# Quantised weights prepared first, and the masks of the first cross-attention as two half-width matmuls

### What is the reference?

```
x = x + L0_attn(ln(x))                       # 16 heads, soft-capped scores
x = x + L0_xattn(ln(x), ctx, gate, mask)     # 16 heads of 8, context of 77 rows
x = x + L0_ffn(ln(x))                        # weights and activations quantised to four bits
x = x + L1_attn(ln(x))
x = x + L1_xattn(ln(x), ctx)
x = x + L1_ffn(ln(x))                        # mixture of 8 experts
```

```
logits = einsum('bhqd,bhkd->bhqk', q, k) / sqrt(dh)
logits = logits + ((1.0 - mask) * -1e9)[:, None, :, :]
attn = softmax(logits) * group_prob[:, None, :, :]
```

### What was edited?

In `prepare`, the DMAs of the three matrices and of the constants are issued first and have a semaphore of their own (`q_in`); the other weights follow (`w_in`), and the 16 broadcasts go to ACT's queue behind its 15 small loads (`small_in`). DVE waits for `q_in` alone and quantises first. The steps on block scales run once over the 96 blocks of all three matrices, and the rounding is done with a magic number: ACT writes `abs(a) * GRID` to PSUM, and DVE takes the maximum of that and `GRID`, adds `a` and subtracts again, in two operations. The copies of PE's products come behind. `x` is no longer waited for in `prepare`: the first attention waits for the first piece ahead of its first statistics, and for the other seven ahead of its third group.

```diff
             def statistics(q):
+                if isinstance(q.at, int) and q.at == 1:
+                    dve.wait_ge(core.x_first, 16)
+                if isinstance(q.at, int) and q.at == 1 + 2 * UNIT:
+                    dve.wait_ge(core.x_in, 16 * (core.n_batch // PER_ITER - 1))
...
-            sp.dma_start(const[:], inp["const"]).then_inc(sem["small_in"], 16)
-            for dst, src in loads:
-                sp.dma_start(dst, src).then_inc(sem["small_in"], 16)
+            for dst, src in q_loads:
+                sp.dma_start(dst, src).then_inc(sem["q_in"], 16)
+            for dst, src in w_loads:
+                sp.dma_start(dst, src).then_inc(sem["w_in"], 16)
...
         def _(act):
             act.wait_ge(sem["zero"], 1)
             for dst, src in row_loads:
                 act.dma_start(dst, src).then_inc(sem["raw_in"], 16)
+            for dst, src in loads:
+                act.dma_start(dst, src).then_inc(sem["small_in"], 16)
+            for k in range(3):
+                act.wait_ge(sem["scaled"], k + 1)
+                if GRID_BANK[k] == 3:
+                    act.wait_ge(sem["max_bc"], 1)
+                act.activation(psum[:, GRID_BANK[k], :], qa[:, 4 * k * P:4 * (k + 1) * P], ACT.Abs, scale=GRID).then_inc(sem["grid"], 1)
...
         def _(dve):
+            dve.wait_ge(sem["q_in"], N_Q)
+            link(dve.tensor_reduce(amax[:], groups(qraw[:]), AX_X, ALU.max, apply_absolute_value=True))
+            dve.tensor_reduce(mx[:], by_weight(amax[:]), AX_X, ALU.max).then_inc(sem["max"], 1)
...
+            for k in range(3):
+                a, q, grid = part(qa[:], k), part(wq[:], k), psum[:, GRID_BANK[k], :]
+                dve.wait_ge(sem["grid"], k + 1)
+                dve.wait_ge(sem["scaled"], k + 1)
+                link(dve.scalar_tensor_tensor(out=a, in0=grid, scalar=GRID, in1=a, op0=ALU.max, op1=ALU.add))
+                link(dve.scalar_tensor_tensor(out=q, in0=grid, scalar=GRID, in1=a, op0=ALU.max, op1=ALU.subtract))
+                link(dve.tensor_scalar(q, q, FP4_MAX, -FP4_MAX, ALU.min, ALU.max))
+                dve.tensor_tensor(groups(q), groups(q), bc(sc8[:, k * NG:(k + 1) * NG], 2, 16), ALU.mult).then_inc(sem["wq_ready"], 1)
...
-            for k in range(3):
-                cols = slice(4 * k * P, 4 * (k + 1) * P)
-                quantize(dve, chain, qraw[:, cols], wq[:, cols], 4 * P, gs[:, k:k + 1], t).then_inc(sem["wq_ready"], 1)
-                dve.wait_ge(sem["wq_ready"], k + 1)
-            dve.wait_ge(core.x_in, 16 * (core.n_batch // PER_ITER))
```

```diff
-                sp.dma_start(mask[s][:], rows("mask_BxSxS2_ik1", t)).then_inc(sem[f"mask_in{s}"], 16)
+                for k in range(2):
+                    for half in range(2):
+                        sp.dma_start(mask[s][64 * k:64 * k + 64, half], rows("mask_BxSxS2_ik1", t)[64 * half:64 * half + 64]
+                                     ).then_inc(sem[f"mask_in{s}"], 16)
...
-                for k in range(2):
-                    for g in range(4):
-                        pe.matmul(psum[:, S_BANK + g, 0:W].rearrange("p (j m) -> p j m", m=NCTX), core.far[k][:],
-                                  bc(neg[q.s][:, n, :], 1, J), start=(k == 0), stop=False)
+                for g in range(4):
+                    for k in range(2):
+                        r = slice(64 * k, 64 * k + 64)
+                        pe.matmul(psum[r, S_BANK + g, 0:W].rearrange("p (j m) -> p j m", m=NCTX), core.far[:],
+                                  bc(neg[q.s][:, k, n, :], 1, J), start=True, stop=False)
```

More of the change, by code:

```diff
@@ L404, in segment @@
                 if l:
-                    ln.statistics(dve, l, lambda b: quad_cols(core, l, b))
+                    statistics(l)
                 if c:
@@ L449, in _ @@
             first = Quad(1, 0)
-            ln.statistics(dve, first, lambda b: quad_cols(core, first, b))
+            statistics(first)
             blank(dve, 0, sem["zeros"])
@@ L854, in prepare @@
     core.ones = core.sb("ones", [P, P])
-    core.far = [core.sb(f"far{k}", [P, P], F16) for k in range(2)]
+    core.far = core.sb("far", [P, P // 2], F16)
     core.bo_rows = core.sb("bo_rows", [P, C], BF16)
@@ new lines, in _ @@
+            dve.tensor_scalar(diag[0:3, 0:3], core.ident[0:3, 0:3], mrow[0:3, 0:1], None, ALU.mult).then_inc(sem["diag"], 1)
+            dve.wait_ge(sem["max_bc"], 1)
+            link(dve.reciprocal(gs[:], psum[:, 3, 0:3]))
+            link(dve.tensor_scalar(gs[:], gs[:], FP8_MAX * FP4_MAX, None, ALU.mult))
+            link(dve.scalar_tensor_tensor(out=by_weight(scale[:]), in0=by_weight(amax[:]), scalar=1.0 / FP4_MAX, in1=bc(gs[:], 2, NG),
+                                          op0=ALU.mult, op1=ALU.mult))
@@ new lines, in _ @@
+            link(dve.reciprocal(inv[:], power[:]))
+            link(dve.tensor_tensor(by_weight(inv[:]), by_weight(inv[:]), bc(gs[:], 2, NG), ALU.mult))
+            link(dve.tensor_scalar(inv[:], inv[:], 1.0 + 2.0 ** -23, None, ALU.mult))
+            part = lambda ap, k: ap[:, 4 * k * P:4 * (k + 1) * P]
+            for k in range(3):
+                dve.tensor_tensor(groups(part(qa[:], k)), groups(part(qraw[:], k)), bc(inv[:, k * NG:(k + 1) * NG], 2, 16),
+                                  ALU.mult).then_inc(sem["scaled"], 1)
@@ L1125, in l0_cross @@
         cx, ctxT = pair("ctx", [NCTX, QUAD, C]), sb("ctxT", [P, QUAD * NCTX])
-        gate, mask = pair("gate", [P, QUAD, NCTX]), pair("mask", [P, QUAD, NCTX], I32)
-        neg = pair("neg", [P, QUAD, NCTX], F16)
+        gate, mask = pair("gate", [P, QUAD, NCTX]), pair("mask", [P, 2, QUAD, NCTX], I32)
+        neg = pair("neg", [P, 2, QUAD, NCTX], F16)
         v = pair("v", [P, QUAD * H, VW])
```

143 lines of the change are left out of this document (64 added, 79 removed).

### What did one profiled run look like?

How to read it: one execution, slowest core, us unless ns; L and a number is a source line. 1 busy time by engine, 2 the same in 40 slices (tenths; PEclk the granted TensorE clock), 3 DMA queues, 4 the chain that set the end, 5 groups by cost and what they waited for, 6 DMA issues and landing times. The chain is left out here.

```text
span 2508.3 us, 50896 instructions
## 1 busy us (share of the span) xinstructions
PE 1885.9 (75%) x16165; PEld 1365.9 (54%) x16174; DVE 1762.3 (70%) x4140; ACT 1458.9 (58%) x2564; POOL 1141.6 (46%) x1090
## 2 busy tenths in 40 slices
PE   1677777699999924444556569999858988889888
PEld 1455555476767602222334347777636666666666
DVE  4799996588888679997555548888845555455553
ACT  1588887477777644554222257777725565565654
POOL 1466665488888748876111047888820000000000
PEclk7699998699999955555777779999979999999999
DMA  4000000100000030000000000000000000000000
GB/s 131 1 1 0 0 0 2 27 18 21 17 21 18 4 101 0 0 0 1 0 0 0 0 16 8 5 8 5 1 1 1 9 8 8 0 8 8 8 8 9
DMA packets 54153, 29.90 MB, mean 12 GB/s; under 512 B 18776, under 2 KB 50608, under 8 KB 54064
## 3 DMA queue, kind: packets, MB, share of 16 engines
q1 hardware_dynamic: 53920, 28.75, 4.2%
q10 hardware_dynamic: 144, 0.05, 0.0%
HBM read 24.60 MB, written 4.19 MB: 11 GB/s over the span
## 5 line engine op out<-in xcount | busy, mean ns | idle before, releaser
L3056 DVE SCALAR_TENSOR_TENSOR m_z<-psum,bias_col,m_hb 128x304 f32<-128x304 f32 x256 | 134.4, 532 | 208.1 <-ACT m_hb L2912 199.8
L2912 ACT ACTIVATE m_hb<-psum,bias_col 128x304 f32<-128x304 f32 x256 | 131.0, 512 | 171.6 <-PE psum L2811 171.0
L182 POOL TENSOR_SCALAR mln_ve<-mln_mv 128x4 f32<-128x4 f32 x16 | 4.5, 281 | 490.1 <-DVE mln_mv L149 490.1
L2811 PE MATMUL psum<-m_xt,w_fc 128*128 128x304 f32 x512 | 175.5, 424 | 4.5 <-ACT m_xt L2904 4.5
L1408 POOL TENSOR_TENSOR x_gated<-x_score,x_gate 128x1232 f32<-128x1232 f32 x64 | 166.5, 2601 | 22.0 <-ACT x_score L1343 18.6
L2814 PE MATMUL psum<-m_xt,w_gate 128*128 128x304 f32 x512 | 175.0, 423 | 0.0
L2823 PE MATMUL psum<-m_hid,w_proj 128*128 128x304 f32 x512 | 172.2, 423 | 0.0
L1350 ACT COPY x_pT<-psum 77x512 f32<-77x512 f32 x256 | 136.2, 583 | 57.7 <-PE psum L1221 57.4
L1415 POOL TENSOR_TENSOR x_gated<-x_gated,x_rden 128x1232 f32<-128x1232 f32 x64 | 143.9, 2248 | 44.0 <-DVE x_rden L1494 38.8
L463 POOL TENSOR_SCALAR_AFFINE_SELECT a_prob<-a_prob 128x1024 f32<-128x1024 f32 x128 | 137.7, 1098 | 54.4 <-ACT a_prob L508 53.7
L502 ACT ACTIVATE a_prob<-psum 128x1024 f32<-128x1024 f32 x128 | 129.6, 1029 | 49.7 <-PE psum L612 29.7
(11 more groups left out here) (400 smaller groups left out, 5675.5 us busy)
## 6 DMA issues: line engine op xcount, KB each, us to landing
x_ctx<-in_ctx_dram SPq DMA_DIRECT2D x32, 154.0 KB
x_resident<-in_x_dram SPq DMA_DIRECT2D x8, 512.0 KB, 7.3
out_dram<-x_resident SPq DMA_DIRECT2D x8, 512.0 KB, 3.2
x_mask<-in_mask_BxSxS_ik_dram SPq DMA_DIRECT2D x16, 154.0 KB, 2.9
x_gate<-in_fside_BxSxS_dram SPq DMA_DIRECT2D x16, 154.0 KB, 2.6
w_fc<-in_L_ffn_w_c_fc_dram SPq DMA_DIRECT2D x1, 2048.0 KB, 10.3
w_gate<-in_L_ffn_w_gate_dram SPq DMA_DIRECT2D x1, 2048.0 KB, 15.4
const<-in_const_dram SPq DMA_DIRECT2D x1, 607.0 KB, 3.6
```

The source lines that it names most:

```text
L2811: pe.matmul(psum[:, 2 + k % 2, 0:N * K], core.w_fc[:, e, f * P:(f + 1) * P], rhs, start=True, stop=True).then_inc(sem["h_ps"], PER_STEP)
L2912: act.activation(hb[:, k % 2, :], psum[:, 2 + k % 2, 0:N * K], ACT.Identity, bias=bias[:, fcb + k:fcb + k + 1]).then_inc(sem["h"], PER_STEP)
L3056: dve.scalar_tensor_tensor(out=z[:, k % 2, :], in0=psum[:, 4 + k % 2, 0:N * K], scalar=bias[:, gb + k:gb + k + 1], in1=hb[:, k % 2, :], op ...
```

### How fast was the old version?

| | |
|---|---|
| median of 3 runs | 2510.61 us (2507.99 to 2510.91) |
| the profiled execution, its own time | 2510.06 us |
| its span, first to last instruction | 2508.3 us |
| PE busy over the span | 1885.9 us (75%) |
| DVE busy | 1762.3 us (70%) |
| ACT busy | 1458.9 us (58%) |
| POOL busy | 1141.6 us (46%) |
| mean granted TensorE clock | 0.861 of 2.4 GHz |

### What happened to the run time?

Faster: a run takes 1.6% less time than it did.

The changed kernel takes **2470.95 us** (median of 4 runs, 2469.43 to 2471.4) against 2509.3 for the kernel before beside it (2505.33 to 2510.91, 4 runs): a ratio of 0.9839, 95% interval 0.9823 to 0.9855. The forecast was 2467, its range 2453 to 2485. The profiled execution took 2469.43 with a span of 2467.7, 40.6 less than before; 43.5 had been forecast.

The account below looks back on a forecast made before the run. The prediction took waits to bound the preparation and a chain through DVE the steady cross-attention. Savings of 28.5 (preparation) and 15 (masks), 43.5 off 2510.06, gave 2466.6, with the median 2467 us; range 2453 to 2485.

Parts of the forecast that it names:

- A chain that leaves PE twice per group is the real bound: Steady first cross-attention: PE waits for DVE ahead of masks (0.67 us) and queries (0.86); two of four mask groups on path.
- the steady stretch is PE's after all: Rival, first cross-attention: PE is the bound, so all four mask groups per group count; 2452 us, chance 0.15.
- slower: Rival, mask matmuls: halves neither overlap nor hide their loads, 0.89 us more per batch; 2517 us, chance 0.03.
- Masks to scores: First cross-attention: half-width matmuls on different columns run at once, so 0.68 us per batch, 0.48 less.
- 0.8 per group and 15 in all: First cross-attention: 0.96 - 0.16 = 0.8 us per group, 12 in 15 groups, plus 3 in the fill.
- 0.16 longer: Steady cross-attention: `neg` on 616 elements runs 0.16 us longer, on the path, about 1.4, still ending with POOL.
- landed by 16.5 (the last one before took 3.2 from 21.78): Preparation: the weights are issued by 12.8 us and landed by 16.5.
- the broadcasts as a rival: Rival, preparation: broadcasts land late and hold `alpha`, or ACT's queue holds the absolute values; costing 8 us, 2475, chance 0.09.
- The split: End of the preparation: POOL's split of `x_bvo` takes 3.0 us and ends last, at 30.0.
- the way to the statistics: End of the preparation: 2.4 us for the barrier after POOL's split, so the first attention's statistics start at 32.4.

Follow-up runs that it names:

- twice_02: Changed kernel with PE doing all eight mask matmuls twice in batches 0 and 2 of each group; 2480.1 us, ratio 0.9893.
- upper_twice_13: Changed kernel with PE doing the four upper-half mask matmuls twice in batches 1 and 3 of each group; 2469.95 us, ratio 0.9838.
- masks_only: Kernel before with only the masks in halves (DMAs, `neg`, `far`, mask matmuls), its preparation unchanged; 2492.88 us, ratio 0.9939.
- neg_act: Changed kernel with `neg` made on ScalarE (ACT) and not on VectorE (DVE); 2488.53 us, ratio 0.9917.
- own_rows: Changed kernel whose 13 broadcasts of 128 biases each read 128 different rows of a weight matrix, outputs no longer valid; 2462.37 us, ratio 0.9793.
- bcast_sp: Changed kernel with the 16 broadcasts issued by SP behind the weights and not by ACT beside them; 2472.4 us, ratio 0.9847.
- prep_only: Changed kernel with the masks as they were before, so only the preparation is changed; 2484.24 us, ratio 0.9891.

### Why was the prediction right, and where it was off?

- **What bounds the steady stretch: right.** "A chain that leaves PE twice per group is the real bound", with two of four mask groups on it: shown by twice_02 and upper_twice_13. The rival "the steady stretch is PE's after all" is out. One reading was too strong: the 0.67 ahead of the masks stands in every second group only (5.7 us in 7 waits), so PE's two waits come to 16.5 in the steady stretch, and not to the 23 that the rival "slower" let them absorb; its 2517 would have been some 6 higher.
- **Masks to scores: right.** 0.68 forecast, 0.67 measured. The reason given, that matmuls on different columns run at once, was right and needs no neighbours. The Trainium skill's rule in the prediction (TensorEngine Tiling (Array Packing), Restrictions and Gotchas: no fast weight load with column tiling) cost nothing that shows here: eight loads of 64 columns took 0.42 in all and lay beside the 0.74 of the matmuls.
- **0.8 per group and 15 in all: right in the mechanism and the size.** 25.17 less 24.34 is 0.83 per group; masks_only measured 15.1. The profiled execution of the changed kernel shows 12.0, because PE was at the lower clock in the tail: its turns of the weights took 1.99 where they had taken 1.10, and the stretch from the last queries to the end 45.6 in place of 42.8. Three executions of the table have such a tail (425.0 to 425.2) and five have it at full clock or nearly (421.3 to 421.9), masks_only among them, so it belongs to the execution and not to the masks.
- **`neg` "0.16 longer": right on the path, wrong as a duration.** Forecast 1.4, measured 1.58 and 1.88. It ended 0.34 after POOL's multiplication in place of 0.17, and that difference, 0.17, is what was on the path; the rest is waiting. What the prediction missed is how much `neg` in this place costs with its waiting: 1.2 per group (24.34 to 23.15), as neg_act shows.
- **The preparation: the step that failed is the arrival of the weights**, "landed by 16.5 (the last one before took 3.2 from 21.78)". They landed at 21.5, 5.0 later, and at 23.2 to 24.3 in seven others with the same preparation. The price of 3.2 came from a DMA with no broadcasts beside it; the change put 16 of them into a second queue right beside the weights. Of the 5.0, 3.1 came in issuing (ended at 15.9 and not at 12.8) and 1.9 in landing (5.5 behind the last issue and not 3.7). With distinct rows (own_rows) the weights land at 18.5, so 2.9 of the 5.0 are the reading of one row 128 times; with no broadcasts beside them (bcast_sp) they land at 15.1, before the forecast. The prediction did name the broadcasts as a rival, but had them land late themselves and hold `alpha`. They landed at 22.5, `alpha` was made at 26.8 without waiting for them, and it was the weights that they held. The other terms were near: the matrices at 8.4 (7.3 forecast), quantised at 25.8 (24.6), and `x_bvo` 10.4 after the weights (10.4). This last is luck: PE's folds ran at 1.2 GHz in this execution, and where they ran at 2.4 it took 8.4 to 9.3. The split took 3.0 as said; the way to the statistics 2.9 and not 2.4. ACT's table load of 1.28 had been overlooked; DVE waited 0.77 for it, in the shadow of the weights.
- **The rest.** The prediction counted 44 DMAs ahead of `x` at 0.48 each; there are 41, and one issue took 1.67. Most of the others are 0.47 to 0.48 apart, so no term moves. No gain was forecast in the passes that keep their code; the profiled pair shows 5.9. 5.7 of it are in the first attention, and masks_only and prep_only give them to neither half of the change. The last pass is 660.8 in both kernels with the old preparation, and 656.8 to 659.6 with the new one (neg_act apart). DVE's list is shorter then, too; whether that is the cause was not tried.

So the total came out well partly by luck: the preparation gave 5.8 less than said and the cross-attention 3.0 less, and 5.9 of that came back in passes that the change doesn't touch.

### What carries over to other kernels?

Price a moved DMA by what will run beside it and not by its own earlier row: here broadcasts of one row to all partitions were slow and held up the queue next to them. Where a busy engine has even short pauses that name the same releaser, follow the chain to that engine; what is saved off the chain, as in batches 1 and 3 here, is worth nothing. A DVE operation that ends at a fixed distance behind POOL's, as `neg` does, costs the rest of POOL's, so try it on another engine; and look at all passes afterwards, since a shorter list can slow a loop that nobody touched.

### What did the runs show of the hardware?

- Sixteen DMAs, of which thirteen read a row of 512 bytes 128 times: the engines busy 0.24 of the time at 53 GB/s with nothing else in the queues (bcast_sp), where other loads moved 271 (bcast_sp) and the weights with broadcasts from distinct rows 276 to 292 (own_rows). Beside the weights they brought the whole down to 133 GB/s at 11 to 15 us.
- The two halves of PE's columns each work through their own matmuls: a matmul of L1213 started at 578.44, ahead of one of L1208 (578.57) that stood in front of it, and eight in a row on one half took 1.21 whether the other half had four or eight.
- DVE's conversion of 616 elements from int32 to float16 ended 0.33 to 0.34 after POOL's multiplication in every steady group (0.47 alone, up to 2.84 beside it); DVE's addition of float32 from PSUM and SBUF ran beside it at its usual 0.68.
- A shorter DVE list (neg_act) brought pauses of DVE of 29.8 us in all into a later loop, and 36 records in the queue that carries instructions in place of 7; a cheap instruction with the same waits in the old place took both away.
- The granted clock in the windows view was 1.00 for the whole preparation after, while a record that had taken 0.27 took 0.42; that trace's first clock record lies at 82 us. Ahead of the first clock record, the durations of PE's own records tell the level.
